# A small vision transformer layer: values of a pair made one step later, keys of a group masked by one DVE operation, replications moved behind h

### What does this kernel compute?

```python
tok = patches @ W_emb + b_emb; h = concat(cls, tok) + pos      # 16 images x 37 tokens x 192
q, k, v = per head: h @ Wq + bq, h @ Wk + bk, h @ Wv + bv      # 12 heads of 16
weights = softmax(causal(q @ k.T) / 4)
h = layernorm(h + (weights @ v) @ Wo + bo)
logits = h @ Wr + br; top 2 of 8 experts, softmax over the two
gate, up = clipped (h @ Wgu + bgu)
y = sum over the two experts of share * (((up + 1) * gate * sigmoid(1.702 * gate)) @ Wd + bd)
out = layernorm(h + y)
```

### What does the change do?

The Pool engine waits for all parts of h before it replicates any, and zeroes the queries earlier. Zeroing of sel_sb goes to DVE, its copy to ACT. A group's keys are made by one DVE operation over four heads with the mask broadcast; the tile holds one pair-major row per head. The zeroing of the unused columns of the values moves behind the remainders of h on DVE. Only the last chunk of the embedding, not the last two, is finished bank by bank. On TensorE and DVE the values of pair p - 1 come in step p.

```diff
-            keys = sb(att, "keys", [P, QG, PAIRS, QH, SEQ])
+            keys = sb(att, "keys", [P, QG, QH, HALF])
...
                 pool.tensor_tensor(we_sb[:, a:b, D:2 * P], we_raw[:, a:b, P:D],
                                    we_sb[:, a:b, P:D].bitcast(F32), ALU.subtract).then_inc(we_lo_done, 1)
+                if a == 0:
+                    pool.memset(queries[:], 0.0).then_inc(pool_zero, 1)
...
-            pool.memset(queries[:], 0.0).then_inc(pool_zero, 1)
-
-            needs = ((2, 0), (2, 2), (4, 4))
-            for dst, src, (hi, lo) in zip(rep, (h_ahi, h_alo, h_bst), needs):
-                pool.wait_ge(h_hi_done, hi)
-                if lo:
-                    pool.wait_ge(h_lo_done, lo)
+            pool.wait_ge(h_hi_done, 4)
+            pool.wait_ge(h_lo_done, 4)
+            for dst, src in zip(rep, (h_ahi, h_alo, h_bst)):
...
-            pool.memset(sel_sb[:].bitcast(F32), 0.0).then_inc(pool_zero, 1)
-            pool.wait_ge(sel_in, 16)
-            pool.wait_ge(pool_zero, 3)
-            pool.tensor_scalar(sel_sb[0:40, :], sel_raw[:], 1.0, 1.0, ALU.mult, ALU.mult).then_inc(sel_done, 1)
...
             act.activation(causal_bf[:], col("causal"), ACT.Copy).then_inc(const_done, 1)
+            act.wait_ge(sel_in, 16)
+            act.wait_ge(sel_zero, 1)
+            act.activation(sel_sb[0:40, :], sel_raw[:], ACT.Copy).then_inc(sel_done, 1)
...
-                if g == QG - 1:
-                    act.wait_ge(key_bias_done, 1)
-                    for h in range(KEYS_ON_ACT):
...
-                        act.activation(keys[:, g, :, h, :], qk_bank(g, 1), ACT.Identity,
-                                       bias=key_bias[:, h:h + 1], scale=keep).then_inc(k_act_done, 1)
...
-            dve.memset(values[:, :, :, :, VH * HD:VW], 0.0).then_inc(zero_fill, 1)
+            dve.memset(sel_sb[:].bitcast(F32), 0.0).then_inc(sel_zero, 1)
...
-            dve.tensor_scalar(key_bias[:], col("head_mask")[:, 0:KEYS_ON_ACT],
-                              sm[:, COL["bk"][0] + QG - 1:COL["bk"][0] + QG], None, ALU.mult)\
-                .then_inc(key_bias_done, 1)
...
+            dve.memset(values[:, :, :, :, VH * HD:VW], 0.0).then_inc(zero_fill, 1)
             for g in range(QG):
                 dve.wait_ge(qk_ps, 2 * g + 1)
...
-                for h in range(KEYS_ON_ACT if g == QG - 1 else 0, QH):
...
-                    dve.tensor_scalar(keys[:, g, :, h, :], qk_bank(g, 1), bias, keep, ALU.add, ALU.mult)\
-                        .then_inc(k_done, 1)
+                dve.scalar_tensor_tensor(
+                    out=keys[:, g], in0=bank[QK_BANK[2 * g]][:, 0:HALF].unsqueeze(1).broadcast_to([P, QH, HALF]),
+                    scalar=sm[:, COL["bk"][0] + g:COL["bk"][0] + g + 1],
+                    in1=col("head_mask").unsqueeze(2).broadcast_to([P, QH, HALF]),
+                    op0=ALU.add, op1=ALU.mult).then_inc(k_done, 1)
...
             for p in range(PAIRS + 1):
-                if p == 0:
-                    value_rows(0)
                 pair_step(p)
-                if 1 <= p < PAIRS:
-                    value_rows(p)
+                if p >= 1:
+                    value_rows(p - 1)
...
-            for c in range(CHUNKS - 2):
+            for c in range(CHUNKS - 1):
...
-                for c in (CHUNKS - 2, CHUNKS - 1):
-                    for terms, x in ((HI_TERMS, x_hi), (LO_TERMS, x_lo)):
+                c = CHUNKS - 1
+                for terms, x in ((HI_TERMS, x_hi), (LO_TERMS, x_lo)):
...
-                                   keys[:, g, p].rearrange("d h k -> d (h k)"), start=False, stop=(g == QG - 1))
+                                   keys[:, g, :, p * SEQ:(p + 1) * SEQ], start=False, stop=(g == QG - 1))
...
-            pair_values(0)
             for p in range(PAIRS + 3):
                 if p < PAIRS:
                     scores(p)
-                if 1 <= p < PAIRS:
-                    pair_values(p)
+                if 1 <= p <= PAIRS:
+                    pair_values(p - 1)
```

More of the change, by code:

```diff
@@ L54 @@
 WE_GROUPS = ((0, 1), (1, 2), (2, 4), (4, 6))
-KEYS_ON_ACT = 2
 LOTS = 6
@@ L159, in build_program @@
                 h_bst = sb(proj, "h_bst", [P, TOKENS], F32R)
-                key_bias = sb(proj, "key_bias", [P, KEYS_ON_ACT])
             shifted = sb(att, "shifted", [PAIR_TOKENS, 2, SCORES])
@@ L196, in build_program @@
         pool_zero = sem("pool_zero")
+        sel_zero = sem("sel_zero")
         prep_done = sem("prep_done")
-        const_done, const_hi_done, const_lo_done, key_bias_done, bu1_done = (
-            sem(n) for n in ("const_done", "const_hi_done", "const_lo_done", "key_bias_done", "bu1_done"))
+        const_done, const_hi_done, const_lo_done, bu1_done = (
+            sem(n) for n in ("const_done", "const_hi_done", "const_lo_done", "bu1_done"))
         x_hi_done, x_lo_done = sem("x_hi_done"), sem("x_lo_done")
@@ L204, in build_program @@
         wqk_hi_done, wqk_lo_done = sem("wqk_hi_done"), sem("wqk_lo_done")
-        qk_ps, q_done, k_done, k_act_done = (sem(n) for n in ("qk_ps", "q_done", "k_done", "k_act_done"))
+        qk_ps, q_done, k_done = (sem(n) for n in ("qk_ps", "q_done", "k_done"))
         rep_done, v_ps, v_done = sem("rep_done"), sem("v_ps"), sem("v_done")
@@ L390, in _ @@
             pool.wait_ge(wv_lo_done, 1)
-            pool.wait_ge(sel_done, 1)
             def split_lo(k):
@@ L509, in _ @@
                 act.wait_ge(qk_ps, 2 * g + 1)
-                if g == QG - 1:
-                    act.wait_ge(key_bias_done, 1)
-                    for h in range(KEYS_ON_ACT):
-                        keep = sm[:, COL["head_mask"][0] + h:COL["head_mask"][0] + h + 1]
-                        act.activation(keys[:, g, :, h, :], qk_bank(g, 1), ACT.Identity,
-                                       bias=key_bias[:, h:h + 1], scale=keep).then_inc(k_act_done, 1)
                 act.wait_ge(qk_ps, 2 * g + 2)
@@ L672, in _ @@
                     rests(n - 1)
+            dve.memset(values[:, :, :, :, VH * HD:VW], 0.0).then_inc(zero_fill, 1)
             for g in range(QG):
                 dve.wait_ge(qk_ps, 2 * g + 1)
-                bias = sm[:, COL["bk"][0] + g:COL["bk"][0] + g + 1]
-                if g == QG - 1:
-                    dve.wait_ge(k_act_done, KEYS_ON_ACT)
-                for h in range(KEYS_ON_ACT if g == QG - 1 else 0, QH):
-                    keep = sm[:, COL["head_mask"][0] + h:COL["head_mask"][0] + h + 1]
-                    dve.tensor_scalar(keys[:, g, :, h, :], qk_bank(g, 1), bias, keep, ALU.add, ALU.mult)\
-                        .then_inc(k_done, 1)
+                dve.scalar_tensor_tensor(
[3 more added lines that the diff above has]
+                    op0=ALU.add, op1=ALU.mult).then_inc(k_done, 1)
             def value_rows(p):
@@ L994, in _ @@
             for out_bank in range(4):
-                for c in (CHUNKS - 2, CHUNKS - 1):
-                    for terms, x in ((HI_TERMS, x_hi), (LO_TERMS, x_lo)):
-                        for b, w in terms:
-                            if b == out_bank:
-                                mm = embed(b, w, x, c, False, c == CHUNKS - 1 and x is x_lo)
+                c = CHUNKS - 1
+                for terms, x in ((HI_TERMS, x_hi), (LO_TERMS, x_lo)):
+                    for b, w in terms:
+                        if b == out_bank:
+                            mm = embed(b, w, x, c, False, x is x_lo)
                 mm.then_inc(emb_done, 1)
@@ L1041, in scores @@
                     pe.wait_ge(q_done, 2 * QG)
-                    pe.wait_ge(k_done, QG * QH - KEYS_ON_ACT)
+                    pe.wait_ge(k_done, QG)
                 if p >= 2:
```

### Where does the old version spend its time?

One profiled execution on the slowest core, in us unless ns is written; L12 is line 12 of the kernel. 1 busy time (PEld: TensorE's weight loads), 2 busy tenths in 40 slices (PEclk: granted clock), 3 DMA queues, 4 the chain that ended last, 5 costly groups with the idle time before them and its releaser, 6 DMA issues.

```text
span 129.4 us, 2792 instructions
## 1 busy us (share of the span) xinstructions
PE 115.1 (89%) x955; PEld 107.0 (83%) x955; DVE 109.9 (85%) x267; ACT 69.5 (54%) x163; POOL 93.4 (72%) x95
## 2 busy tenths in 40 slices
PE   6788994999899999999798997889999989999740
PEld 2377895989799999899697996889999979999640
DVE  5989997979967488789879799989998999697971
ACT  4485333836666667786474554446645454456510
POOL 7399999996999857956077979935778987765100
PEclk9999999999999999999999999999999999999996
DMA  3999900005355444000000000000000000000012
GB/s 89 353 403 334 382 35 5 0 3 136 98 148 180 114 110 114 6 5 0 0 0 0 8 0 0 0 0 5 0 0 0 5 0 5 0 0 0 0 61 80
DMA packets 4159, 8.66 MB, mean 67 GB/s; under 512 B 442, under 2 KB 1418, under 8 KB 4146
## 3 DMA queue, kind: packets, MB, share of 16 engines
q1 hardware_dynamic: 4146, 8.50, 20.7%
HBM read 8.04 MB, written 0.45 MB: 66 GB/s over the span
## 4 chain that ended last, share of the span: by engine, by line
PE 52%; DVE 27%; issue 8%; ACT 4%; DMA 3%; POOL 1%; DVEq 1%; SPq 1%; POOLq 0%
PE bank L1151 17%; PE bank L1194 11%; DVE hid_lo L876 5%; PE bank L1013 4%; PE bank L1050 4%; DVE hid L867 3%; DMA we_raw<-w_emb 3%; PE bank L1066 3%; DVE x_lo L626 3%; PE bank L1091 3%; PE bank L1077 2%; PE bank L1174 2%; POOL probs L409 1%; DVE up L850 1%; DVE shifted L714 1%
## 5 line engine op out<-in xcount | busy, mean ns | idle before, releaser
L426 POOL TENSOR_TENSOR sig_w<-sig,spread 128x256 f32<-128x256 f32 (+1 forms) x24 | 22.9, 954 | 16.0 <-DVE hid L867 6.6
L579 ACT ACTIVATE sig<-gate 128x256 f32<-128x256 f32 (+1 forms) x24 | 10.8, 451 | 21.5 <-DVE gate L844 21.5
L397 POOL TENSOR_TENSOR experts_lo<-stage,experts_hi 128x704 fp32r<-128x704 f32 x12 | 20.1, 1683 | 1.7 <-ACT experts_hi L500 1.6
L433 POOL TENSOR_TENSOR glu<-sig_w,gate 128x256 f32<-128x256 f32 (+1 forms) x22 | 19.7, 894 | 1.7
L1194 PE MATMUL bank<-experts_hi,hid_hi 128*128 128x192 f32 (+1 forms) x60 | 16.6, 277 | 2.7 <-DVE hid_lo L876 2.7
L876 DVE TENSOR_TENSOR hid_lo<-hid,hid_hi 128x256 fp32r<-128x256 f32 (+1 forms) x24 | 17.4, 733 | 0.1
L1194 PE MATMUL bank<-experts_hi,hid_lo 128*128 128x192 f32 (+1 forms) x60 | 16.2, 270 | 0.0
L1194 PE MATMUL bank<-experts_lo,hid_hi 128*128 128x192 f32 (+1 forms) x60 | 16.2, 270 | 0.0
L1151 PE MATMUL bank<-h_ahi,experts_hi 128*128 128x256 f32 (+1 forms) x48 | 15.0, 313 | 0.0
L844 DVE TENSOR_SCALAR gate<-bank,sm 128x256 f32<-128x256 f32 (+1 forms) x24 | 12.4, 518 | 3.0 <-PE bank L1151 3.0
L1194 PEld LDWEIGHTS bank<-experts_hi,hid_hi 128*128 128x128 f32 (+1 forms) x60 | 10.9, 182 | 4.2 <-DVE hid_lo L876 3.9
(11 more groups left out here) (165 smaller groups left out, 348.6 us busy)
## 6 DMA issues: line engine op xcount, KB each, us to landing
stage<-w_experts SPq DMA_DIRECT2D x12, 352.0 KB, 3.1
x_raw<-x_t SPq DMA_DIRECT2D x6, 296.0 KB, 5.2
we_raw<-w_emb SPq DMA_DIRECT2D x1, 480.0 KB, 3.9
wqk_raw<-w_qk SPq DMA_DIRECT2D x1, 384.0 KB, 6.4
out<-result SPq DMA_DIRECT2D x2, 192.0 KB, 2.0
sm<-small SPq DMA_DIRECT2D x1, 271.5 KB, 6.6
sel_raw<-sel SPq DMA_DIRECT2D x1, 240.0 KB
wv_raw<-w_v SPq DMA_DIRECT2D x1, 192.0 KB, 7.0
```

Source lines behind the costliest of these rows:

```text
L397: pool.tensor_tensor(experts_lo[:, lot, cols], stage[:, k % STAGES, :], experts_hi[:, lot, cols].bitcast(F32), ALU.subtract).then_inc(spli ...
L426: pool.tensor_tensor(sig_w[:, r, 0:n], sig[:, r, 0:n], spread[:, r, 0:n], ALU.mult)\
L433: pool.tensor_tensor(glu[:, r, 0:n], sig_w[:, r, 0:n], gate[:, u % GU_RING, 0:n], ALU.mult)\
L579: act.activation(sig[:, u % RING, 0:n], gate[:, u % GU_RING, 0:n], ACT.Sigmoid, scale=ALPHA)\
```

### How fast was the old version?

| | before |
|---|---|
| median of 3 runs (us) | 131.23 (131.22 to 131.32) |
| profiled execution (us) | 131.2 |
| its span (us) | 129.4 |
| TensorE matmul (PE) busy | 115.1 us, 89% |
| VectorE (DVE) busy | 109.9 us, 85% |
| GpSimd (POOL) busy | 93.4 us, 72% |
| ScalarE (ACT) busy | 69.5 us, 54% |
| chain that ended last, by engine | PE 52%, DVE 27%, issue 8%, ACT 4% |

### Faster or slower?

New time over old: 1.0034, so close to no change.

| | before | after |
|---|---|---|
| median (us) | 131.21 of 20 runs (131.14 to 131.45) | 131.73 of 20 runs (131.30 to 132.44) |
| ratio, 95% interval | | 1.0034 (1.0024 to 1.0044) |
| profiled execution (us) | 131.2 | 131.82 |
| its span (us) | 129.4 | 130.0 |
| TensorE busy | 115.1 us, 89% | 116.2 us, 89% |

The change made the kernel 0.52 us slower. 130.7 us, faster, had been forecast. The times after fall into two groups, 8 runs from 131.30 to 131.51 us and 11 from 131.70 to 131.97 (one took 132.44); those before lie within about 0.3 us.

A forecast was written before the change was run, and what follows sets the result against it. A serial chain into attention, with TensorE nearly always busy from the first scores, bounds the kernel. 1.4 us gained minus 0.85 lost is 0.55 net: 131.23 becomes about 130.7 us, between 130.0 and 131.4.

The forecast's parts named there:

- the start's net gain of 1.4 us: Start of attention: 1.3 us from the unstalled remainder plus 0.1 us from constants; last queries end near 25.9 instead of 27.27 us.
- a small constant: DVE at the start: a shorter list of constants was estimated to take a further 0.1 us off the path.
- the stall: Second h_bst remainder on DVE, held by Pool's replication: 1755 ns should become about 0.46 us, taking 1.3 us off the path.
- the keys: DVE, per group: one operation about 1.4 us instead of 2.06 for four keys; ready near 24.8 us, ahead of the queries.
- The feared case: Key operation on DVE as long as four or longer: keys end after queries, gain about 0.6 us, at least 131.5 us.
- the late values: TensorE, end of attention: last pair's value matmuls occupy 1.07 us, of which about 0.85 us goes onto the path.
- The 0.17 us of idle time: TensorE between last scores and last transpose of probabilities: the only idle time there for the last pair's value matmuls.

### Why was the prediction wrong?

The forecast was 130.7 us: 1.4 us gained at the start of attention, 0.85 us lost at its end. Measured were 131.73 us against 131.21.

- **Main cause.** The change sped up one chain and put new work at the head of the same chain. Zeroing the one-hot matrix on DVE before the embedding took back about half of the start's gain or more, and the values made one step late cost more than was left. With only the one-hot work (the zeroing, and ACT's copy) moved behind the keys and queries, and the values' zeroing back in its old place, the changed kernel took 130.77 us, 0.96 us less. With only the values put back it took 130.55 us, 1.18 us less. With both it took 129.89 us, 1.3 us below the kernel before. The other parts of the change (the embedding's new order, the earlier zeroing of the queries) are still in this last kernel, and the start's whole gain is there: its first scores begin at 26.00 us instead of 27.37 in the kernel before. Nor did the values' zeroing in its new place hold anything up: it runs ahead of the keys, and those end a microsecond before the queries.
- **The step that failed** is the start's net gain of 1.4 us; in the changed kernel's trace it was 0.34 us (first scores at 27.03 instead of 27.37). The forecast counted what left DVE (a stalled remainder, a small constant) and put at nothing what came to DVE and ACT in its place. The zeroing of the one-hot matrix takes 1.34 us where that of the values' unused columns took 0.91 us, and it stands before the first remainder of x, which starts at 6.62 instead of 6.08 us. The changed kernel's chain runs from this zeroing through that remainder and the embedding to the query and key matmuls.
- **Mostly DVE's half, by these runs.** ACT's copy takes 1.5 us and can't start before its transfer has landed, but in the changed kernel's trace it had ended (15.35 us) 0.85 us before ACT rounded h (16.20), which waited for DVE. Two runs that differ only in its place, both without the early zeroing, took 135.98 us with the copy early and 135.91 with it late (both have products over 40 rows, which make them about 5 us longer). A zeroing made as long in the kernel before gave a median 0.5 us longer (131.71), with an interval (0.9987 to 1.0046) that doesn't settle it; in its trace a transfer was late, too.
- **Right: the stall.** That the second remainder of h_bst waits for the Pool engine's replication was read correctly: 1755 ns before, 459 ns with the replications moved, in the changed kernel's own trace. With the one-hot work out of the way the matmuls behind it started at 19.63 us (forecast: 19.65) and the scores at 26.00.
- **Right: the keys.** One operation per group took 1.40 us (estimate: 1.4; four keys took 2.02 us by the rows, not 2.06), under the Pool engine's replications, and ended before the queries. The feared case, key operations as dear as four, with at least 131.5 us, did not come; that the time is above 131.5 has the other cause.
- **Right, a little small: the late values.** From the first scores to the last transpose of probabilities TensorE took 25.65 us instead of 24.69, 0.96 us more (forecast: 0.85); with the values back it took 24.70 again. The 0.17 us of idle time in front of that transpose didn't help: it now waits 0.15 us for DVE's copy of the transpose before it.
- **Hence the forecast's sum was right for a kernel that wasn't the one changed:** with the one-hot work moved off the start the measured time is 130.77 us, with 130.7 forecast.
- **What stays open.** From 129.89 us, the late values alone add 0.88 us (130.77) and the early one-hot work alone 0.66 us (130.55); together they would give 131.43. The earlier of the changed kernel's two groups of runs (131.30 to 131.51 us) lies there; the later one (131.70 to 131.97), which holds the median, is 0.3 us above it, and what puts a run into it isn't shown. The clock need not be it: in the changed kernel's trace TensorE idled 1.28 us and then ran at 1.2 GHz for more than 3 us, and its h_bst matmuls began at 20.66 us; with the values put back the traced execution, also one of the later ones of its kernel (130.92 us; the earlier took 130.51 to 130.58), had the full clock from 5 to 20 us, and they began at 20.72. Four matmuls of zeros in that gap brought 131.48 us, too little to tell from 131.73 by the intervals. How a remainder that starts 0.54 us later grows to 0.66 and 0.96 us is not shown either.

### What carries over to other kernels?

When a change frees an engine, list what the same diff puts onto that engine and onto its partners earlier in the same chain, with durations: here 0.54 us more in front of DVE's first remainder cost 0.66 us and more at the end. Idle time behind an operation is a reserve only for the engine that idles: TensorE waited for the same remainder, 1.28 us instead of 0.78. Work that fills a wait for free, as the first pair's values did, costs nearly its full length (0.96 of 1.02 us) once it is moved to where the engine is never idle.

### What did the runs show of the hardware?

A DVE operation that reads two SBUF tensors stood nearly still beside a Pool operation that had begun before it. The h_bst remainder started at 19.15 us, inside a replication that ended at 20.59, and ended at 20.91, after 1755 ns instead of 459; in the run with the longer zeroing it happened again (1.76 us). Its twin, under way since 18.59 us when that replication began at 18.71, took its 459 ns, and the replications that began beside a remainder took 1.88 and 1.89 us where the third took 1.69. The operation on the keys reads PSUM and one SBUF tensor; three of them took 4.20 us in all, without a gap, during replications of 1.69 us each. The Trainium skill's GPSIMD Engine Reference, section Specifications, says that the Pool engine shares its SBUF interfaces with VectorE, with contention for DVE instructions that have two SBUF inputs; the trace agrees, and shows the size.

A product over fewer rows was dearer. The 24 products over the one-hot matrix, in a run with 128 rows and in one whose products take only the 40 filled rows of the matrix (shortest/median/longest ns, first and last start):

```profile
L1156 PE MATMUL bank<-route_st,sel_sb x24: 276/317/385, 63.9 to 118.2; 128*128 128x256 f32 x12, 128*128 128x336 f32 x12
```

```profile
L1153 PE MATMUL bank<-route_st,sel_sb x24: 380/400/420, 63.9 to 123.3; 40*128 40x256 f32 x12, 40*128 40x336 f32 x12
```

The median grows by 83 ns only, but between two runs that both have the one-hot work behind the queries, with 128 rows and with 40, the time grew from 130.77 to 135.91 us, 0.21 us per product: the neighbours lose their overlap, too. From the start of the matmul before such a product to the start of the one behind it passed 0.29 us with 128 rows (81.19 to 81.48 in the changed kernel) and 0.52 us with 40 (81.94 to 82.46). The Trainium skill's page TensorEngine Tiling (Array Packing), section Key Properties, says that changing the tiling mode drains TensorE. The runs agree if 40 rows count as another mode, which none of them shows; the price was about 0.2 us per product here.
